# A gated cross-attention and FP4 feed-forward block: keys' transfers issued by ScalarE, heads side by side, one load queue

**Profile.** The page is one execution under the profiler, slowest core; times in us unless marked ns, Lnnn a source line. Parts: engine busy times, 40 slices in busy tenths (PEclk is TensorE's granted clock), DMA queues, the critical chain, the costliest instruction groups (busy, mean ns, idle before and its releaser), DMA issues.

```text
span 2211.2 us, 47544 instructions
## 1 busy us (share of the span) xinstructions
PE 1965.7 (89%) x15944; PEld 1107.3 (50%) x15944; DVE 1983.8 (90%) x4924; ACT 1268.0 (57%) x3432; POOL 1360.5 (62%) x1507
## 2 busy tenths in 40 slices
PE   0144899999999999999999999999999999999996
PEld 0143455555555555555555555554555555555542
DVE  4999799999989899899999899899999999999984
ACT  3255666565665566565666556665566556665530
POOL 1425567666666667676666666676666666666641
PEclk9966999999999999999999999999999999999998
DMA  7113466665666565665666565666566655666542
GB/s 245 30 23 57 87 116 122 126 107 112 112 122 120 97 114 117 123 118 106 115 117 117 105 112 112 123 119 111 109 118 117 118 110 108 117 118 119 99 73 46
DMA packets 768517, 239.75 MB, mean 108 GB/s; under 512 B 744336, under 2 KB 744336, under 8 KB 768272
## 3 DMA queue, kind: packets, MB, share of 16 engines
q1 hardware_dynamic: 765001, 233.05, 55.2%
q10 hardware_dynamic: 3271, 3.66, 0.5%
HBM read 41.95 MB, written 16.78 MB: 27 GB/s over the span
## 4 chain that ended last, share of the span: by engine, by line
PE 40%; SPq 23%; DMA 8%; POOL 7%; DVE 6%; issue 4%; ACT 4%; POOLq 0%; DVEq 0%; ACTq 0%
SPq L528 13%; PE ps_f L1319 5%; SPq L542 5%; PE ps_f L1320 5%; PE ps_f L1321 5%; PE ps_d L1319 5%; PE ps_d L1320 5%; PE ps_d L1321 5%; DMA ha<-hhl 4%; POOL se L640 2%; DMA gp<-in_fside_BxSxS 2%; POOL se L636 2%; ACT p L868 2%; DMA xqT<-xhl 1%; PE ps_p L1320 1%
## 5 line engine op out<-in xcount | busy, mean ns | idle before, releaser
L1319 PE MATMUL ps_f<-WGU,xqT 128*128 128x512 f16 (+1 forms) x1536 | 559.5, 364 | 12.0 <-DMA xqT<-xhl 8.0
L1320 PE MATMUL ps_f<-WGU,xqT 128*128 128x512 f16 (+1 forms) x1536 | 558.9, 364 | 0.0
L1321 PE MATMUL ps_f<-WGU,xqT 128*128 128x512 f16 (+1 forms) x1536 | 558.7, 364 | 0.0
L792 ACT ACTIVATE sg<-ps_f,un 128x256 f32<-128x256 f32 (+1 forms) x384 | 168.3, 453 | 561.4 <-PE ps_f L1321 560.7
L824 ACT ACTIVATE se<-se,nmax 128x120 f32<-128x120 f32 x1024 | 388.2, 381 | 0.7
L636 POOL TENSOR_TENSOR se<-se,gp 128x480 f32<-128x480 f32 x256 | 307.9, 1203 | 122.0 <-ACT se L824 122.0
L640 POOL TENSOR_TENSOR se<-se,rden 128x480 f32<-128x480 f32 x256 | 290.3, 1134 | 109.8 <-DVE rden L1179 87.5
L1319 PE MATMUL ps_d<-WD,ha 128*128 128x512 f16 x704 | 267.9, 381 | 24.4 <-DMA ha<-hhl 23.9
L1149 DVE CUSTOM_DVE_ANT_0 se<-ps_s,neg 128x120 f32<-128x120 f32 x1024 | 224.1, 276 | 65.9 <-POOL neg L651 48.1
L1320 PE MATMUL ps_d<-WD,ha 128*128 128x512 f16 x704 | 267.4, 380 | 0.0
L1321 PE MATMUL ps_d<-WD,ha 128*128 128x512 f16 x704 | 267.3, 380 | 0.0
(11 more groups left out here) (176 smaller groups left out, 4625.7 us busy)
## 6 DMA issues: line engine op xcount, KB each, us to landing
xin<-in_x SPq DMA_DIRECT2D x64, 256.0 KB, 3.0
qs<-qhi SPq DMA_DIRECT2D x512, 32.0 KB, 1.9
out_rows<-x SPq DMA_DIRECT2D x64, 256.0 KB, 2.9
qs<-qlo SPq DMA_DIRECT2D x256, 32.0 KB, 1.9
mraw<-in_mask_BxSxS_ik SPq DMA_DIRECT2D x64, 60.0 KB, 1.9
gp<-in_fside_BxSxS SPq DMA_DIRECT2D x64, 60.0 KB, 1.9
ks<-khi SPq DMA_DIRECT2D x128, 30.0 KB, 1.9
cx<-in_ctx SPq DMA_DIRECT2D x15, 240.0 KB, 3.7
```

The costliest lines, as they stand in the source:

```text
L792: act.activation(sg[:, c % 2, 0:w], ps_f[c % 2][:, 0:w], ACT.Silu, scale=un[:, 4:5])\
L1319: mm(out_, a[0], b[0], start=first, stop=False)
L1320: mm(out_, a[0], b[1], start=False, stop=False)
L1321: return mm(out_, a[1], b[0], start=False, stop=last)
```

**Starting point.**

| what | value |
|---|---|
| median of 3 runs | 2212.2 us (2209.48 to 2212.76) |
| the profiled execution, its own time | 2212.98 us |
| its span | 2211.2 us |
| TensorE busy | 1965.7 us (89%) |
| VectorE busy | 1983.8 us (90%) |
| GpSimd busy | 1360.5 us (62%) |
| ScalarE busy | 1268.0 us (57%) |

**Task.**

```python
# x (16, 512, 512), ctx (16, 120, 512), 16 heads of 32, I = 1408
q = split_heads(layernorm(x) @ wq + bq)
k = split_heads(ctx @ wk + bk);  v = split_heads(ctx @ wv + bv)
attn = softmax(q @ k.T / sqrt(32) + (1 - mask) * -1e9) * fside
x = x + tanh(g_xattn) * (merge_heads(attn @ v) @ wo + bo)
# fq: FP4 rounding in blocks of 16 with the block's largest magnitude / 6 as scale
n = fq(layernorm(x))
h = silu(n @ fq(w_gate).T) * (n @ fq(w_up).T)
x = x + tanh(g_ffn) * (fq(h) @ fq(w_down).T)
```

**Modification.** Three things. The slot of head 4m + a in `qs` and `ks` becomes 4a + m, so that each transfer writes four slots that lie side by side in a partition, and the matmuls read the slot that belongs to their head. The keys' twelve transfers leave SyncE's queue; ScalarE issues them after its `keys()`, in the step that makes them, behind its waits for the low part and for the last scores of that step's tile. The loads of the up weights move from ScalarE's queue to SyncE's, in turn with the gate weights; and GpSimd does its second all-reduce ahead of the first subtraction.

```diff
             for c in range(NCH):
                 load_gu(sp, 0, w_gate, c)
+                load_gu(sp, 1, w_up, c)
...
                             for a in range(4):
-                                sp.dma_start(qs[32 * part:32 * part + 32, a:H:4, :],
+                                sp.dma_start(qs[32 * part:32 * part + 32, 4 * a:4 * a + 4, :],
                                              src[32 * a:32 * a + 32, :, :]).then_inc(qs_in, 16)
-
-                def keys():
-                    N = T + 3
-                    if T.c == 1 and steps_of(N):
-                        sp.wait_ge(k_act, N.b * 5 + 5)
-                        hold()
-                        sp.wait_ge(k_low, N.b + 1)
-                        if (N + -1).begun():
-                            hold()
-                            sp.wait_ge(sc_pe, (N + -1).at(4, 4))
-                        for part, src in enumerate((khi, khi, klo)):
-                            for a in range(4):
-                                sp.dma_start(ks[32 * part:32 * part + 32, a:H:4, :],
-                                             src[32 * a:32 * a + 32, :, :]).then_inc(ks_in, 16)
...
-                    loads(); keys(); store(); queries(); side(); hidden_t(); rows_t(); probs_t(0); probs_t(1)
+                    loads(); store(); queries(); side(); hidden_t(); rows_t(); probs_t(0); probs_t(1)
...
-                    side(); keys(); queries(); probs_t(0); rows_t(); store(); probs_t(1); quantised_t()
+                    side(); queries(); probs_t(0); rows_t(); store(); probs_t(1); quantised_t()
...
             all_max(4, 0, 4)
-            low(0)
             all_max(5, 6, 7)
-            low(1)
-            low(2); low(3)
+            low(0); low(1); low(2); low(3)
...
             ac.dma_start(cx[0:SK, :], ctx[0]).then_inc(cx_in, 16)
-            for c in range(NCH):
-                load_gu(ac, 1, w_up, c)
...
+                def keys_out():
+                    if T.c == 0 and steps_of(T + 4):
+                        N = T + 4
+                        ac.wait_ge(k_act, N.b * 5 + 5)
+                        ac.wait_ge(k_low, N.b + 1)
+                        if (N + -1).begun():
+                            ac.wait_ge(sc_pe, (N + -1).at(4, 4))
+                        for part, src in enumerate((khi, khi, klo)):
+                            for a in range(4):
+                                ac.dma_start(ks[32 * part:32 * part + 32, 4 * a:4 * a + 4, :],
+                                             src[32 * a:32 * a + 32, :, :]).then_inc(ks_in, 16)
...
-                    values_hi(); silu(5); keys()
+                    values_hi(); silu(5); keys(); keys_out()
...
-                    weights(2); context_hi(); keys(); row_magnitude(); values_hi(); prob_hi(1); weights(3)
+                    weights(2); context_hi(); keys(); keys_out(); row_magnitude(); values_hi(); prob_hi(1); weights(3)
...
                     for i in range(4):
-                        j = 4 * u + i
+                        j = NG * i + u
                         last = mm(ps_s[u % 2][:, i * SK:(i + 1) * SK], qs[0:96, j, :],
                                   ks[0:96, j, :], start=True, stop=True)
```

**Estimate beforehand.** The prediction took the kernel as bound by TensorE with VectorE close behind (1965.7 and 1983.8 us busy in 2211.2). It summed 2212 + 82 for the keys' move - 9 at the start = 2285 us, range 2240 to 2315.

**Outcome.** Change in run time: +5.3%.

The changed kernel took 2329.65 us (median of 3 runs, 2325.57 to 2333.08) against 2212.2 before: ratio 1.0533, 95% interval 1.0503 to 1.0564. It is 117 us slower, more than the whole range of the prediction allowed.

The account below looks back on a forecast made before the run.

Parts of the forecast that it names:

- The path of the loss: Each batch: ScalarE's twelve issues delay the exponentials 9 to 10 us, then VectorE's low attention part, so TensorE's output projection stands.
- the price of a batch: Net loss per batch after the 2.9 us removed: 4 to 7 us, in all 60 to 105 us, middle 82.
- The projection's wait: TensorE's output projection would stand 7 to 8 us per batch, waiting for the low part of the attention.
- one extra microsecond: TensorE's next block behind the output projection would stand another microsecond per batch.
- The gain: Moving keys off SyncE's queue removes about 2.9 us idle TensorE time in 15 of 16 batches, about 44 us.
- The sum: 2212 + 82 for the keys' move - 9 at the start = 2285 us.
- The start: Up weights off ScalarE and GpSimd's earlier maximum remove VectorE's 9.24 us wait, and about 9 us of the end.
- Slots side by side: In the key transfers, leave a quarter of the pieces; may bring an issue from 0.60 to 0.5 us, the lower end.

**Why the prediction was right in its way and short in its size.**

The main cause of the 117 us is the time that ScalarE spends issuing the keys' twelve transfers ahead of the next step's exponentials. With those transfers put back on SyncE's queue and all else of the change kept, the kernel took 2193.7 us instead of 2329.7; with nothing but that move made, 2338.4 where the kernel before took 2210.7; with the waits alone and no issue on ScalarE, 2192.8; with six of twelve, 2259.4, about the middle.

- *The path of the loss.* It was foretold: ScalarE issues, the exponentials start 9 to 10 us late, VectorE is held, the low part of the attention comes late, and the output projection on TensorE stands 7 to 8 us. In one measured step the issues took 8.25 us where 7.5 were counted, the table load ahead of the exponentials came 10.94 us behind the work before it, VectorE was idle 10.30 us, and the projection came 8.46 us late. Each link is there, each somewhat larger.
- *The step that failed: the price of a batch, put at 4 to 7 us, with a middle of 82 us for fifteen.* It was 7.4 us on average from batch to batch. Two terms were too small. The projection's wait, put at 7 to 8 us, was 8.4 on average, as the issues took longer than counted. And behind it stood one extra microsecond, argued from the order of work for the block after the projection; TensorE's speed was taken as that of the kernel before, and the clock stood in no term. During the wait the granted clock fell to 0.50: the projection's twelve matmuls took 4.65 us on average over the fifteen places instead of 2.75, and in one of the worst they started 0.43 us apart instead of 0.22. In all TensorE was busy 28.2 us longer than with the keys on SyncE's queue. The Trainium skill (TensorE: Matmul & The Clock Gate, "Part 1: The HAM clock gate", under "Wait — 56ns, not 53.3ns?") gives 426.7 and 215.7 ns from start to start of a matmul of 512 columns at the two levels; this case's trace agrees, with 0.43 and 0.22 us.
- *The gain, 2.9 us of idle TensorE time per batch or 44 us.* The waits went in about that size: beside the kernel before, that for queries fell from 36.3 to 1.1 us and that for the hidden transposes from 23.9 to 17.5, 41.6 together. The emptier queue of SyncE explains at most part of it, and the rest is luck. The slower projection brought TensorE to the scores later, so that the first scores started 9.7 us behind the projection instead of 10.1; and with six of the twelve transfers still on SyncE's queue the wait for queries was 1.3 us too.
- *A place left out.* The sum counted fifteen batches. ScalarE issues the first batch's keys too, while the weights are made: it stood there for 9.21 us in the trace, TensorE's longest wait for a pair of weights rose to 16.0 us from 7.7 with the keys back on SyncE's queue, and from the first to the second batch's keys went 140.7 us instead of 132.0.
- *The start, 9 us gained.* This term was too large. With the up weights' loads and the all-reduce moved alone the kernel took 2209.7 us, ratio 0.9992 (0.9981 to 1.0003). VectorE's wait of 9.24 us went, but it now worked beside GpSimd's four subtractions of 4.1 to 4.3 us, and operations that took 0.34, 0.53 and 0.89 us took 4.08, 4.26 and 4.63. The Trainium skill (SBUF — State Buffer, "Who interferes with whom") says that VectorE, in a mode with two ports or with two inputs from SBUF, and a GpSimd instruction that reads SBUF take one pair of ports by an exclusive lock, and that the later of the two is blocked for the whole instruction. The trace agrees: each of the three lasts as long as one subtraction, within 0.3 us.
- *Slots side by side.* Foretold as issues of perhaps 0.5 us. The median issue of a high query transfer went from 601 to 590 ns, hardly at all. Yet with the keys on SyncE's queue the slots are worth 16 us (2193.7 against 2209.7 with only the start changed); 9.4 of them are the queries' wait (30.4 to 21.0 us). What the rest is was not isolated. With the keys on ScalarE's queue slots and start together are worth 9 (2329.7 against 2338.4); there the queries' wait is 2.7 us without the slots, so that little is left for them to save.
- *The sum.* The forecast of 2285 us was 45 us too low. By the figures above, an estimate: 14 us for the wait of the projection (fifteen times 8.4 less 7.5), 13 for the slower matmuls (28.2 less fifteen of the one microsecond), 9 for the first batch and 8 of the 9 us at the start that did not come, 44 together. Put the other way, the keys' move costs 136 us in the new layout, and slots and start give back some 18 of it (2212.2 less 2193.7).

**What to carry to other kernels.**

An issue is work of the engine that does it, here 0.6 us or somewhat more each, and in line with its arithmetic, though no busy share shows it: ScalarE was 57% busy and still could not take 8.25 us at one point of the step without TensorE standing. Ask not how much idle time an engine has, but how much it has between the place of the issues and the first result that another waits for; a run with the waits alone and one with half of the issues measure that. Here it was some 2.6 us. And where a stall of TensorE is priced in microseconds, look at whether its clock falls behind it, and add what the matmuls lose: here 1.9 us on average behind waits of 8.4 us and as much behind waits of 4.3, so halving the stall did not halve the loss. A wait that disappears behind a longer one is no gain by itself: look at when the work after it starts.

**What the runs showed of the hardware.**

The slowing behind a wait did not go with its length: 27.0 us of added busy time with fifteen waits of 4.3 us, 28.2 with fifteen of 8.4, beside the kernel with the keys on SyncE's queue. Behind the long waits the granted clock was 0.50 at the first matmul of all fifteen projections, and whole again before the last one of eleven. Behind the short waits it was 0.50 at the first matmul of eight, and fell in the other seven when TensorE had begun to work again; in five of these the first matmul still took 0.39 us, and later ones 0.63. With waits of 0.5 us and less (ScalarE waiting and issuing nothing) the projection's clock stayed whole.

A VectorE operation can take as long as the GpSimd instruction beside it: three small ones, 1.76 us together before, took 12.97 us beside GpSimd's subtractions. Taking VectorE's wait of 9.24 us away ahead of such a stretch gained 3 us by the first transposable weights.
